# Row statistics and class tables moved from GpSimd to single steps on VectorE

**Profiler page.** How to read it: one execution, slowest core, us unless ns; L and a number is a source line. 1 busy time by engine, 2 the same in 40 slices (tenths; PEclk the granted TensorE clock), 3 DMA queues, 4 the chain that set the end, 5 groups by cost and what they waited for, 6 DMA issues and landing times.

```text
span 375.1 us, 8826 instructions
## 1 busy us (share of the span) xinstructions
PE 339.0 (90%) x2531; PEld 291.7 (78%) x2531; DVE 270.9 (72%) x937; ACT 271.1 (72%) x709; POOL 254.7 (68%) x377
## 2 busy tenths in 40 slices
PE   7789799899688899999999999999999999999910
PEld 2365466666364599999999999999999999999900
DVE  4799799699676878988654655568685676858840
ACT  1348787798758989997999877999777666666400
POOL 6469888788878786777787777777554270625880
PEclk9899999899989999999999999999999999999975
DMA  7990010010011312321212111211101010100110
GB/s 205 301 301 8 1 46 18 0 42 31 24 40 54 93 49 52 86 74 40 61 49 56 58 51 53 64 55 46 44 24 37 2 51 9 37 23 21 46 43 7
DMA packets 19214, 21.55 MB, mean 57 GB/s; under 512 B 3688, under 2 KB 15344, under 8 KB 19168
## 3 DMA queue, kind: packets, MB, share of 16 engines
q0 software_dynamic: 5600, 12.16, 10.2%
q1 hardware_dynamic: 13568, 8.83, 8.7%
HBM read 12.19 MB, written 8.78 MB: 56 GB/s over the span
## 4 chain that ended last, share of the span: by engine, by line
PE 64%; POOL 17%; DVE 6%; issue 4%; ACT 3%; DMA 1%; SPq 1%; POOLq 0%; ACTq 0%; DVEq 0%
PE ps_h L1273 30%; PE ps_u L1282 12%; PE ps_p L1273 7%; PE ps_t L1282 7%; POOL sorted_rows L1068 5%; POOL rows L1054 3%; POOL rms_inv L1032 2%; PE ps_p L1146 2%; DVE x_bn L1454 1%; DVE state L1547 1%; DMA rows<-in_L_attn_x 1%; PE ps_x L1159 1%; PE ps_q L1203 1%; POOL rows L1056 1%; ACT square L1349 1%
## 5 line engine op out<-in xcount | busy, mean ns | idle before, releaser
L1273 PE MATMUL ps_h<-rows,w_up 128*128 (+1 forms) x1008 | 134.5, 276 | 0.3
L1273 PEld LDWEIGHTS ps_h<-rows,w_up 128*128 128x128 f32 x1008 | 122.6, 192 | 1.8 <-issue 1.3
L1415 ACT COPY w_up<-w_t 128x512 f32 x155 | 94.7, 615 | 4.1 <-PE ps_h L1273 1.0
L1068 POOL DMA_INDIRECT sorted_rows<-rows,slot_i x64 | 70.1, 1095 | 21.7 <-issue 18.6
L1095 POOL DMA_INDIRECT out<-fin,xr x64 | 62.8, 982 | 22.6 <-issue 11.7
L1425 ACT ACTIVATE silu<-ps_h 128x256 f32<-128x256 f32 x126 | 48.1, 383 | 34.6 <-PE ps_h L1273 32.8
L1282 PE MATMUL ps_u<-w_t,y 128*128 x384 | 60.7, 281 | 0.4 <-DVE y L1990 0.3
L2021 DVE SCALAR_TENSOR_TENSOR xr<-ps_u,xr 128x128 f32 (+1 forms) x96 | 33.6, 350 | 36.7 <-PE ps_u L1282 31.3
L1990 DVE TENSOR_TENSOR y<-silu,ps_h 128x256 f32<-128x256 f32 x126 | 51.9, 414 | 8.7 <-ACT silu L1425 8.2
L1082 POOL DMA_INDIRECT xr<-sorted_rows,row_i x47 | 45.0, 957 | 14.4 <-issue 12.0
L1282 PEld LDWEIGHTS ps_u<-w_t,y 128*128 128x128 f32 x384 | 50.4, 191 | 2.1 <-issue 1.2
(11 more groups left out here) (224 smaller groups left out, 566.7 us busy)
## 6 DMA issues: line engine op xcount, KB each, us to landing
rows<-in_L_attn_x SPq DMA_DIRECT2D x16, 256.0 KB, 5.0
xr<-sorted_rows SPq DMA_DIRECT2D x17, 70.0 KB, 1.9
xr<-in_L_ffn_w SPq DMA_DIRECT2D x1, 1024.0 KB, 13.8
sorted_rows<-rows,slot_i POOLq DMA_INDIRECT x64, 2.4
out<-fin,xr POOLq DMA_INDIRECT x64, 2.2
xr<-sorted_rows,row_i POOLq DMA_INDIRECT x47, 2.5
w_in_raw<-in_L_attn_W_in SPq DMA_DIRECT2D x1, 192.0 KB, 2.6
w_out_raw<-in_L_attn_W_out SPq DMA_DIRECT2D x1, 64.0 KB
```

What stands on the lines that cost most here:

```text
L1068: gp.indirect_dma_start(sorted_rows, bass.IndirectOffsetOnAxis(ap=slot_i[:, i:i + 1], axis=0), rows_i[:, i, :], None).then_inc(scattered[k ...
L1273: last = nc.tensor.matmul(to[:, j * P:(j + 1) * P], w_up[:, m % H_RING, j * P:(j + 1) * P], xt_flat[:, bass.ds(at, D)], start=True, stop=True)
L1415: nc.scalar.copy(w_up[:, m % H_RING, :], w_t[:, bass.ds(at, 2 * INTER)]).then_inc(w_up_ready, 1)
```

**Timings so far.**

- time, median of 3 runs: 375.63 us (375.53 to 376.48)
- the profiled execution's own time: 376.8 us
- its span: 375.1 us
- TensorE (PE) busy: 339.0 us, 90%
- VectorE (DVE) busy: 270.9 us, 72%
- ScalarE (ACT) busy: 271.1 us, 72%
- GpSimd (POOL) busy: 254.7 us, 68%
- granted TensorE clock, mean: 0.967
- chain that ended last: PE 64%, POOL 17%, DVE 6%, issue 4%, ACT 3%

**Reference program.**

```python
def _layernorm(x, axis=-1, eps=1e-05):
    m = jnp.mean(x, axis=axis, keepdims=True)
    v = jnp.var(x, axis=axis, keepdims=True)
    return (x - m) / jnp.sqrt(v + eps)
...
        x_norm = _rmsnorm(x, w_norm)          # x * rsqrt(mean(x^2) + 1e-6) * w
        proj = jnp.einsum('btd,de->bte', x_norm, W_in)
        gate_a, gate_r, v = jnp.split(proj, 3, axis=-1)
        a = jax.nn.sigmoid(gate_a)
        r = jax.nn.sigmoid(gate_r)
        v = jax.nn.gelu(v, approximate=False)
        lam = jax.nn.sigmoid(lambda_log)
        u = (1.0 - a) * (r * v) * lam
...
            h = at * h + ut                   # over the 1024 steps of a sequence
...
        return residual + jnp.einsum('bte,ed->btd', y, W_out)
...
        gating = x @ router_w.T
        probs = jax.nn.softmax(gating.astype(jnp.float32), axis=-1)
        topk_w, sel = jax.lax.top_k(probs, TOPK)
...
        h = jnp.einsum('td,eid->tei', x, w1)
        gate = jax.nn.silu(h[..., :INTER])
        y = h[..., INTER:] * gate
        out = jnp.einsum('tei,ehi,te->th', y, w2, combine)
...
    x = _layernorm(x + _L0_attn_ref(x, ...), axis=-1)
    x = _layernorm(x + _L0_ffn_ref(x, ...), axis=-1)
```

**Modification.** The sums and means of x's statistics run on VectorE for all seven batches (before, the last five were on GpSimd), each as a part of its own in the timetable, with waits only where a result is needed. Epsilon and shift of the first layer norm become the parts `z_var` and `x1_shift` on VectorE around the root, which stays on GpSimd. The softmax's scale waits for the root instead of the shift. The tables `class_key` and `first_jump` are computed on VectorE from `expert_a`, `expert_b` and `power`; GpSimd's 28 + 27 memsets go. The whole timetable is written anew (most of it is left out below).

```diff
@@ -63,8 +63,6 @@
 
 
 DECAY_ACT = tuple(range(1,16))
-
-ON_POOL_FROM = 2
 RMS_BATCHES = ((0, 1), (1, 2), (2, 4), (4, 7), (7, 10), (10, 13), (13, 16))
 LN_BATCHES = tuple(b for k in range(CHUNKS) for b in ((FIRST_GROUP[k], FIRST_GROUP[k + 1] - 1),
                                                       (FIRST_GROUP[k + 1] - 1, FIRST_GROUP[k + 1])) if b[0] < b[1])
...
@@ TIMETABLE (numbers are places in one common order; each engine takes its own parts in it) @@
     "x_stats": (
-        40, 69, 99, 217, 233, 285, 324, 432, 476, 492, 554, 770, 872, 901, 978, 1196
+        40, 69, 96, 133, 149, 327, 436, 452, 487, 746, 779, 814, 833, 849, 1179, 1200
+    ),
+    "x_square": (
+        59, 89, 255, 468, 764, 1121, 1498
+    ),
+    "x_halves": (
+        64, 94, 269, 485, 770, 1145, 1504
     ),
     "sum_x": (
-        58, 88, 235, 342, 510, 890, 1214
+        68, 111, 296, 503, 774, 1150, 1531
     ),
     "rms": (
-        88, 111, 276, 351, 573, 984, 1215
+        88, 185, 300, 514, 815, 1154, 1659
+    ),
+    "x_minus": (
+        58, 88, 165, 507, 796, 1013, 1414
     ),
     "x_means": (
-        115, 144, 661, 685, 709, 1149, 1585
+        65, 92, 325, 512, 805, 1021, 1420
+    ),
+    "x_root_mean": (
+        132, 229, 370, 652, 877, 1385, 1754
     ),
...
     "squares": (
-        436, 470, 702, 839, 917, 1115, 1241, 1296, 1413, 1528, 1636, 1788, 2076, 2163, 2344, 2452
+        445, 489, 652, 735, 982, 1050, 1155, 1341, 1478, 1567, 1695, 1949, 2117, 2246, 2406, 2536
+    ),
+    "z_var": (
+        483, 525, 772, 1016, 1198, 1379, 1615, 1730, 2172, 2296, 2482, 2570
     ),
     "x1_root": (
-        508, 541, 1072, 1117, 1434, 1608, 1641, 1765, 2431, 2476, 2509, 2541
+        488, 566, 776, 1026, 1207, 1593, 1620, 1817, 2187, 2411, 2486, 2644
+    ),
+    "x1_shift": (
+        515, 611, 830, 1060, 1250, 1641, 1689, 1848, 2227, 2446, 2513, 2679
     ),
...
@@ -690,6 +719,7 @@
         has_a = sb("has_a", [P, E, CLASSES])
         has_expert = sb("has_expert", [P, E, CLASSES])
         class_key = sb("class_key", [P, CLASSES])
+        class_code = sb("class_code", [P, CLASSES])
         class_row = sb("class_row", [P, CLASSES])
         one_row = sb("one_row", [P, CLASSES])
         place_no = sb("place_no", [P, TILES])
@@ -702,7 +732,6 @@
         x_half = sb("x_half", [P, 2, TILES, 2])
         mean_sq = sb("mean_sq", [P, TILES])
         x_rms = sb("x_rms", [P, TILES])
-        mean_2 = sb("mean_2", [P, TILES])
         minus_mean = sb("minus_mean", [P, 2, TILES])
         square = sb("square", [P, TPG, D])
         z_sum = sb("z_sum", [P, TILES])
@@ -878,7 +909,7 @@
 
         PE, ACT_ENGINE, DVE, SP = (mybir.EngineType.PE, mybir.EngineType.Activation, mybir.EngineType.DVE,
                                    mybir.EngineType.SP)
-        CONSTS = 93
+        CONSTS = 38
         W_LOADS = 16 * 2
 
         ACT_TABLE, PE_TABLES, TABLE_PARTS = 1, 3, 4
@@ -993,13 +1023,6 @@
                         iota(expert_b[:, at:at + n], [[1 if e % 2 == 0 else -1, n]], e + 1 if e % 2 == 0 else E - 1, 0)
                         at += n
                     iota(expert_no[:], [[1, E], [0, CLASSES]], 0, 0)
-                elif part == 2:
-                    for k, (e, f) in enumerate(PAIRS):
-                        const(nc.gpsimd.memset(class_key[:, k:k + 1], float(2 ** (E - 1 - e) + 2 ** (E - 1 - f))))
-                elif part == 3:
-                    for k in range(CLASSES - 1):
-                        step = E * (PAIRS[k + 1][1] - PAIRS[k][1]) + PAIRS[k + 1][0] - PAIRS[k][0]
-                        const(nc.gpsimd.memset(first_jump[:, k:k + 1], float(REGION + step)))
                 else:
                     iota(place_no[:], [[P, TILES]], 0, 1)
                     iota(block_first[:], [[P, TILES]], E * PAIRS[0][1] + PAIRS[0][0], 0)
@@ -1018,43 +1041,17 @@
 
                 first, end = RMS_BATCHES[q]
                 t = slice(first * TPG, end * TPG)
-                if q < ON_POOL_FROM:
-                    gp_once.wait_ge(x_summed, q + 1)
-                else:
-                    gp_once.wait_ge(x_stats, end)
-                    mean, spread = x_bn[:, t, :, 1], x_bn[:, t, :, 2]
-                    halves, squares = x_half[:, 0, t, :], x_half[:, 1, t, :]
-                    mark(nc.gpsimd.tensor_scalar(halves, spread, 2.0 / D, None, ALU.mult))
-                    link(nc.gpsimd.tensor_tensor(squares, mean, mean, ALU.mult))
-                    link(nc.gpsimd.tensor_tensor(halves, halves, squares, ALU.add))
-                    link(nc.gpsimd.tensor_tensor(mean_sq[:, t], halves[:, :, 0], halves[:, :, 1], ALU.add))
-                    link(nc.gpsimd.tensor_scalar(mean_sq[:, t], mean_sq[:, t], 0.5, RMS_EPS, ALU.mult, ALU.add))
+                gp_once.wait_ge(x_summed, q + 1)
                 nc.gpsimd.tensor_tensor(rms_inv[:, t], mean_sq[:, t], minus_half[:, 0:(end - first) * TPG], ALU.pow
                                         ).then_inc(rms_ready, 1)
 
-            def x_means(q):
-
-                if q >= ON_POOL_FROM:
-                    first, end = RMS_BATCHES[q]
-                    t = slice(first * TPG, end * TPG)
-                    gp_once.wait_ge(rms_ready, q + 1)
-                    gp_once.wait_ge(x_means_ready, q)
-                    mark(nc.gpsimd.tensor_tensor(x_rms[:, t], mean_sq[:, t], rms_inv[:, t], ALU.mult))
-                    link(nc.gpsimd.tensor_tensor(mean_2[:, t], x_bn[:, t, 0, 1], x_bn[:, t, 1, 1], ALU.add))
-                    link(nc.gpsimd.tensor_scalar(minus_mean[:, 0, t], mean_2[:, t], -1.0, None, ALU.mult))
-                    nc.gpsimd.tensor_scalar(minus_mean[:, 1, t], minus_mean[:, 0, t], ROOT_D, None, ALU.mult
-                                            ).then_inc(x_means_ready, 1)
-
             def x1_root(q):
 
                 first, end = LN_BATCHES[q]
                 t = slice(first * TPG, end * TPG)
-                gp_once.wait_ge(z_squared, end)
-                link(nc.gpsimd.tensor_scalar(z_sum[:, t], z_sum[:, t], 1.0, LN_EPS, ALU.mult, ALU.add))
-                link(nc.gpsimd.tensor_tensor(rows[:, t, SCALE_AT], z_sum[:, t], minus_half[:, 0:(end - first) * TPG], ALU.pow))
-                gp_once.wait_ge(x_means_ready, batch_of(RMS_BATCHES, end - 1) + 1)
-                nc.gpsimd.tensor_tensor(rows[:, t, SHIFT_AT], minus_mean[:, 0, t], rows[:, t, SCALE_AT], ALU.mult
-                                        ).then_inc(ln_ready, 1)
+                gp_once.wait_ge(z_variance, q + 1)
+                nc.gpsimd.tensor_tensor(rows[:, t, SCALE_AT], z_sum[:, t], minus_half[:, 0:(end - first) * TPG], ALU.pow
+                                        ).then_inc(x1_root_ready, 1)
 
             def scatter(i):
                 k = chunk_of(i // TPG)
@@ -1095,7 +1092,7 @@
                 gp.indirect_dma_start(out_rows, bass.IndirectOffsetOnAxis(ap=xr[:].bitcast(I32)[:, b, TOKEN_AT:TOKEN_AT + 1], axis=0),
                                       fin[:, b % FIN_RING, :], None).then_inc(out_stored[b % FIN_RING], 16)
 
-            run_parts({"x_means": x_means, "rms": rms, "constants": constants, "x1_root": x1_root,
+            run_parts({"rms": rms, "constants": constants, "x1_root": x1_root,
                        "scatter": scatter, "gather": gather, "out_root": out_root, "store": store})
 
         @block.tensor
@@ -1454,32 +1451,65 @@
                     last = nc.vector.bn_stats(x_bn[:, i, :, :].rearrange("p h k -> p (h k)"), x_in[:, i, 0:D])
                 last.then_inc(x_stats, 1)
 
+            done = {}
+
+            def step(name, i, ins):
+                mark(ins)
+                done[name, i] = steps[0]
+
+            def after(name, i):
+                dve_once.wait_ge(dve_step, done[name, i])
+
+            def tiles_of(batch):
+                return slice(batch[0] * TPG, batch[1] * TPG)
+
+            def x_square(q):
+
+                t = tiles_of(RMS_BATCHES[q])
+                dve_once.wait_ge(x_stats, RMS_BATCHES[q][1])
+                mean = x_bn[:, t, :, 1]
+                step("x_square", q, nc.vector.scalar_tensor_tensor(x_half[:, 1, t, :], mean, 0.5, mean, ALU.mult, ALU.mult))
+
+            def x_halves(q):
+                t = tiles_of(RMS_BATCHES[q])
+                after("x_square", q)
+                step("x_halves", q, nc.vector.scalar_tensor_tensor(x_half[:, 0, t, :], x_bn[:, t, :, 2], 1.0 / D,
+                                                                   x_half[:, 1, t, :], ALU.mult, ALU.add))
+
             def sum_x(q):
-
-                if q >= ON_POOL_FROM:
-                    return
-                first, end = RMS_BATCHES[q]
-                t = slice(first * TPG, end * TPG)
-                dve_once.wait_ge(x_stats, end)
-                mean, spread = x_bn[:, t, :, 1], x_bn[:, t, :, 2]
-                halves, squares = x_half[:, 0, t, :], x_half[:, 1, t, :]
-                link(nc.vector.scalar_tensor_tensor(squares, mean, 0.5, mean, ALU.mult, ALU.mult))
```

(165 more changed lines are left out.)

166 lines of the change are left out of this document (83 added, 83 removed), and 188 rows, old and new, of the table TIMETABLE.

**After the run.** The kernel now needs 1.7% less time.

The changed kernel takes 369.88 us (median of four, 369.63 to 371.12); the kernel before, timed beside it, takes 376.06 us. The ratio is 0.9834, 95% interval 0.9801 to 0.9868: 6.2 us faster. The profiled execution took 371.12 us, its span is 367.9 us. Some executions are 1.5% or more longer than the fastest of their kernel, at a lower granted clock; ratios leave these out.

A forecast was written before the change was run, and what follows sets the result against it. TensorE was taken to bound the kernel from about 140 us on, behind a front with VectorE and GpSimd nearly full. About 8 us off GpSimd's chain against 6 added by VectorE left 1 to 2 us: 374.3 us, range 370 to 378.5.

The forecast's parts named there:

- some 28 us of small steps: GpSimd in the first 140 us: statistics 19 us, epsilon 3, shifts 3.9, memsets 1.9 taken off its queue.
- the new order: Whole timetable: said to move nearly everything and widen the range both ways; no gain of its own given.
- 8 us won on GpSimd: Front: a quarter to a third of the 28 us taken off GpSimd estimated to lie on the chain.
- 6 us added on VectorE: Front: over half of VectorE's 10 us of added steps estimated to lie on the chain.
- VectorE's added work, said to be 10 us: Front: statistics, epsilon, shift and class steps put on VectorE at 0.17 us each, about 10 us.
- Work after 140 us is the same, so only the front can give time: Both kernels: work after 140 us is equal, so only the first 140 us can give or take time.
- TensorE's idle time bounds the gain: From 20 to 140 us: TensorE's idle 7.3 + 5.9 us bounds most of what can be won.
- The rival, VectorE as the true limit and 378 us: Front: VectorE's 10 us of small steps delay scans and residuals; 378 us; slower by over 0.3% given 0.37.
- Its wait for GpSimd's x1 rows before the shifted logits: VectorE in the front: up to 7.5 us of waiting returned; by the rival, off its path, giving nothing.
- The 55 memsets: GpSimd's queue in the front: counted as 1.9 us of the 28 us taken off.

**Why the forecast of 374.3 us missed 369.9 us.**

**The direction was right, the size was not, and half of the mechanism was missing.** The prediction gave a gain of 1 to 2 us with 370.0 to 378.5 us as range; it is 6.2 us, 369.88 us, just outside. It gave "faster by over 0.3%" a chance of 0.47, so the right direction was little more than the likelier side of an open question.

**The main cause** is that some 28 us of small steps left GpSimd's in-order queue in the first 140 us together with an order of all engines that uses the room. Neither does it alone. With all the moves under the old order the kernel took 376.0 us (kernel before on that chip 377.0, difference not clear of nothing). With the new order, but statistics, epsilon and shift on GpSimd, it took 388.6 us, 11.5 more than before. Under the new order the moves are worth 17.7 us by the medians: statistics 12.8, epsilon and shift 5.2, each good to a few us. Put differently, the moves come first with about 1.0 us, and the order adds about 5.2 on top of them.

**That the queue matters** is shown by 45 GpSimd steps that write to tiles nobody reads, put into the changed kernel: its fastest execution took 379.8 us, 8.9 us lost. With the real statistics put back it took 383.7 us. The traces agree. Before, VectorE and TensorE stood still one behind the other around 100 us, 3.5 and 3.9 us, until GpSimd had worked through its scatters, roots and small steps to one shift; after the change TensorE's wait at that place is 0.3 us, and the last scatter starts 17.4 us sooner. GpSimd's share of the chain of waits, 17% before and 1% after, proves nothing: the second chain starts at 122 us. For epsilon and shift the room in the queue isn't told apart from the chain of values between root and shift.

**The step that failed: the new order was put at nothing.** The prediction said that it moves nearly everything and only widened the range for it. The order is worth about 5.2 us. For the moves by themselves 1 to 2 us was a good forecast, as they bring 1.0 us under the old order; but that was in part luck, since both terms behind it, 8 us won on GpSimd against 6 us added on VectorE, were shares estimated without a row to show them. Under the new order 17.7 of the 28 us taken off GpSimd reach the end, not 8.

**VectorE's added work, said to be 10 us, was mis-sized too.** The rows of the new steps do add up to about 10 us, but the engine's busy time grew by 2.7 us, and by 5.7 us with the same moves under the old order. Where two neighbours don't need each other's results their spans overlap. A stretch of the changed kernel (start us, us):

```profile
87.45 0.16 DVE L1511 TENSOR_TENSOR rows<-minus_mean,rows 128x8 f32<-128x8 f32 x1
87.53 0.17 DVE L1886 TENSOR_SCALAR used<-used 128x28 f32<-128x28 f32 x1
87.62 0.17 DVE L1819 TENSOR_TENSOR early_jump<-first_jump,avail 128x28 f32<-128x28 f32 x1
87.74 0.19 DVE L1891 SCALAR_TENSOR_TENSOR used<-used,avail 128x28 f32<-128x28 f32 x1
87.84 0.30 DVE L1831 TENSOR_TENSOR early_gone<-early_gone,early_jump 128x140 f32<-128x140 f32 x1
```

and, from the kernel before, linked steps that each need the one in front:

```profile
4.46 0.17 DVE L1466 SCALAR_TENSOR_TENSOR x_half<-x_bn 128x8 f32<-128x8 f32 x1
4.66 0.17 DVE L1467 SCALAR_TENSOR_TENSOR x_half<-x_bn,x_half 128x8 f32<-128x8 f32 x1
```

In the first stretch the steps are listed with 0.16 to 0.19 us and the next one starts 0.08 to 0.12 us after each; the linked one starts 0.20 us after. So where the order puts independent steps side by side, they take somewhat over half of their listed time here. Single steps with the waits put off, instead of linked ones, allow this. The rest of the difference is long steps that are no longer held up: at the start of the kernel one 128x4 step took 1.73 us beside the memsets and 0.16 after, the first x_norm 1.66 and 0.68, the scaling of W_in 1.26 and 0.41.

**"Work after 140 us is the same, so only the front can give time": right.** TensorE still runs almost without a gap from 160 us to its last matmul, and the tail behind it is about 17.5 us long in both. But **"TensorE's idle time bounds the gain"** left out its clock. Of the 7.2 us between the two profiled spans only about 3.4 us came from idle time; 3.8 us came from busy time, 3.0 of it from the same 96 projection matmuls, whose mean fell from 651 to 620 ns (655 to 615 for those of the other bank). Before, six of them ran at the lower clock, four in the first 20 us and two near 71 us; after, none. One further stretch at the lower clock, from 105 to 108 us, came right behind the standstill of 3.9 us, so there fewer standstills gave time twice. For the first 20 us this isn't shown, as the clock there differs between the kernels without following the change.

**The rival, VectorE as the true limit and 378 us, did not happen.** Its wait for GpSimd's x1 rows before the shifted logits fell from 7.5 to 1.7 us. But it was close: from 20 to 60 us VectorE is now busy 39.9 of 40 us, and under the old order its added steps ate what the freed queue gave.

**The 55 memsets** were booked as 1.9 us of queue. Alone they bring 0.7 us by the medians, not told apart from nothing, though in the trace a VectorE step of 0.17 us stops taking 1.73 and the first transpose comes 1.1 us sooner.

What stays open: the moves under the old order were tried with one placing of the new parts. GpSimd waited there 17.6 us for sums and 10.2 us for slots that VectorE had late in its order; how much of the 5.2 us another placing of these few parts alone would give wasn't tried. The idle steps rest on one comparable execution, and how much of their loss is their own meeting with VectorE at SBUF was not measured. The changed kernel was not timed on the chips of the experiments.

**What to carry to other kernels.**

When engines run fixed orders, a move of work and the order are one change: price the move under the best order that it allows, since under the old one the freed engine only waits. On a queue that is in the chain of waits, count every small step in front of what others wait for, even one whose result nobody needs soon. Before two chains are compared, see how far back each of them goes. Cost independent short steps by the distance of their starts and not by their listed length, and add to idle time won what the clock gives back.

**What was not expected of the hardware.**

- 24 steps that were listed with 0.25 and 0.32 us on GpSimd in the kernel before, 6.8 us in all, cost 5.2 us of the whole kernel when they were put back; the same steps on VectorE are listed at 0.157 and 0.160 us.
- A run of 55 memsets of about 0.09 us listed each, which overlap and take 1.9 us in all, held one VectorE step of 0.17 us for 1.73 us.
- The same GpSimd step varies by a factor of five: the sign flip of the means (128x12 at most) took 0.25 us in one batch and 1.25 in another of the kernel before, while VectorE was nearly full; its mean was 0.661 us.
